# Self-attention: DVE's long operations on rows between the two scans of a step instead of behind both

## What was changed

Six operations of DVE, each on 1024 or 512 columns of rows in SBUF, are issued between `top(t, s, 0)` and `top(t, s, 1)` of their step; they were issued behind `top(t, s, 1)`. These are `low(0)` in step 1, `low(1)` in step 3, `rope_add(0)` in step 5, `normalise` in step 6, and `low_qk` (in the first pairs alone) and `rope_add(1)` in step 7. The shorter operations that read PSUM stay behind both. No other engine's program changes.

```diff
--- before.py
+++ after.py
@@ -1063,17 +1063,26 @@
                 def body(t, u):
                     for s in range(STEPS):
                         top(t, s, 0)
+                        if s == 1 and real(t + 1):
+                            low(0, t + 1, 1 - u)
+                        if s == 3 and real(t + 1):
+                            low(1, t + 1, 1 - u)
+                        if s == 5 and real(t + 2):
+                            rope_add(0, t + 2)
+                        if s == 6 and real(t - 1):
+                            normalise(t - 1, 1 - u)
+                        if s == 7 and split(t + 3):
+                            low_qk(t + 3)
+                        if s == 7 and real(t + 2):
+                            rope_add(1, t + 2)
                         top(t, s, 1)
                         if s == 0:
                             if real(t + 2):
                                 rope_cos(0, t + 2)
                             if real(t):
                                 combine(t, 1)
-                        if s == 1:
-                            if real(t):
-                                negated(t, 1)
-                            if real(t + 1):
-                                low(0, t + 1, 1 - u)
+                        if s == 1 and real(t):
+                            negated(t, 1)
                         if s == 2:
                             if real(t + 2):
                                 rope_cos(1, t + 2)
@@ -1082,8 +1091,6 @@
                         if s == 3:
                             if real(t + 2):
                                 rope_cos(2, t + 2)
-                            if real(t + 1):
-                                low(1, t + 1, 1 - u)
                             if real(t - 1):
                                 reciprocals(t - 1)
                         if s == 4:
@@ -1091,19 +1098,8 @@
                                 rope_cos(3, t + 2)
                             if real(t + 1):
                                 combine(t + 1, 0)
-                        if s == 5:
-                            if real(t + 1):
-                                negated(t + 1, 0)
-                            if real(t + 2):
-                                rope_add(0, t + 2)
-                        if s == 6:
-                            if real(t - 1):
-                                normalise(t - 1, 1 - u)
-                        if s == 7:
-                            if split(t + 3):
-                                low_qk(t + 3)
-                            if real(t + 2):
-                                rope_add(1, t + 2)
+                        if s == 5 and real(t + 1):
+                            negated(t + 1, 0)
 
                 low_qk(0)
                 low_v(0)
```

## The computation

```python
def _rope(x, sin, cos):
    xe, xo = x[..., ::2], x[..., 1::2]
    return jnp.stack((xe * c - xo * s, xe * s + xo * c), axis=-1).reshape(x.shape)

attn_in = _adaln(x, cond, ln1_w, ln1_b, g1_w, g1_b, b1_w, b1_b)
q = _heads(attn_in @ wq)
k, v = jnp.split(attn_in @ wkv, 2, axis=-1)       # then _heads of both
q, k = _rope(q, sq, cq), _rope(k, sk, ck)
sim = jnp.einsum('bhnd,bhmd->bhnm', q, k) * DH ** (-0.5)
a = jax.nn.softmax(sim, axis=-1)
o = jnp.einsum('bhnm,bhmd->bhnd', a, v)
x = o @ wo + bo + x
```

## Baseline

| | |
|---|---|
| median of 3 runs | 2387.76 us (2382.87 to 2391.87) |
| the profiled execution | 2384.38 us, span 2382.6 us, mean granted TensorE clock 0.964 |
| 400 to 1400 us of the span (self-attention, 21 pairs) | TensorE busy 983.82 us, DVE 753.77, ScalarE 477.85, GpSimd 892.41; granted clock 1.00 |

### Its profile

One profiled execution on the slowest core, in us unless ns is written; L12 is line 12 of the kernel. 1 busy time (PEld: TensorE's weight loads), 2 busy tenths in 40 slices (PEclk: granted clock), 3 DMA queues, 4 the chain that ended last, 5 costly groups with the idle time before them and its releaser, 6 DMA issues. The chain is left out here.

```text
span 2382.6 us, 34988 instructions
## 1 busy us (share of the span) xinstructions
PE 2176.8 (91%) x13356; PEld 1446.8 (61%) x13356; DVE 1659.9 (70%) x1749; ACT 1111.0 (47%) x1115; POOL 1755.3 (74%) x784
## 2 busy tenths in 40 slices
PE   5489999999999999999999999998596999597998
PEld 4345555555555555555555555553594888597888
DVE  5487877777777777777777777772594999596232
ACT  4234544445444444454445444544352656354544
POOL 8257888898889888988898889898244999353111
PEclk9699999999999999999999999999797999798999
DMA  4411211211121112111221121111552455440000
GB/s 138 150 62 41 85 50 63 80 63 45 63 72 63 54 54 81 60 48 63 72 63 54 55 80 63 46 37 36 199 192 92 166 178 174 173 176 35 18 26 26
DMA packets 127992, 196.62 MB, mean 83 GB/s; under 512 B 37041, under 2 KB 92081, under 8 KB 123505
## 3 DMA queue, kind: packets, MB, share of 16 engines
q1 hardware_dynamic: 127856, 194.77, 24.3%
HBM read 95.64 MB, written 47.71 MB: 60 GB/s over the span
## 5 line engine op out<-in xcount | busy, mean ns | idle before, releaser
L1132 POOL TENSOR_TENSOR sums<-sums,probs 128x1024 f32<-128x1024 f32 x384 | 990.3, 2579 | 172.0 <-ACT probs L925 147.4
L1016 DVE TENSOR_REDUCE maxima<-tops 128x2 f32<-128x1024 f32 x505 | 615.2, 1218 | 358.7 <-PE tops L861 358.7
L925 ACT ACTIVATE probs<-scores 128x2048 f32<-128x2048 f32 x256 | 480.6, 1877 | 535.3 <-PE scores L882 526.1
L896 PE MATMUL o_ps<-probs,v_tokens 128*64 128x512 f32 x2048 | 493.2, 602 | 0.0
L896 PEld LDWEIGHTS o_ps<-probs,v_tokens 128*64 128x64 f32 x2048 | 130.1, 136 | 253.3 <-issue 253.0
L861 PE MATMUL tops<-k_hi,q_hi 64*128 64x512 f32 x1010 | 226.8, 445 | 36.8 <-DVE maxima L1016 36.8
L878 PE MATMUL scores<-q_hi,k_hi 64*128 64x512 f32 x1024 | 202.9, 392 | 1.8 <-DVE maxima L1016 1.3
L878 PE MATMUL scores<-q_hi,k_lo 64*128 64x512 f32 x1024 | 203.1, 392 | 0.0
L878 PE MATMUL scores<-q_lo,k_hi 64*128 64x512 f32 x1024 | 202.5, 391 | 0.0
L1127 POOL TENSOR_TENSOR sums<-probs 128x1024 f32<-128x1024 f32 x64 | 158.0, 2469 | 11.4 <-ACT probs L925 11.4
L861 PEld LDWEIGHTS tops<-k_hi,q_hi 64*128 64x128 f32 x1010 | 95.2, 184 | 115.9 <-DVE maxima L1016 73.2
(11 more groups left out here) (188 smaller groups left out, 4892.9 us busy)
## 6 DMA issues: line engine op xcount, KB each, us to landing
q_rotated<-q_rows SPq DMA_DIRECT2D x64, 256.0 KB, 2.3
k_rotated<-k_rows SPq DMA_DIRECT2D x64, 256.0 KB, 4.0
divisor<-inv_d SPq DMA_DIRECT2D x64, 256.0 KB, 3.8
o_self<-o_raw SPq DMA_DIRECT2D x32, 512.0 KB, 2.9
po_o_raw<-o_self SPq DMA_DIRECT2D x16, 1024.0 KB, 4.8
ca_q_swapped<-ca_q_rows SPq DMA_DIRECT2D x64, 256.0 KB, 2.4
o_cross<-ca_o_sb SPq DMA_DIRECT2D x32, 512.0 KB, 3.1
pc_o_raw<-o_cross SPq DMA_DIRECT2D x16, 1024.0 KB, 4.8
```

The lines of the kernel that those rows point to most:

```text
L896: mm = nc.tensor.matmul(o_ps[head[h]], tokens[:, 2 * kp + j, dims], probs[s % 2][:, j, h], start=(s % 4 == 0 and j == 0), stop=(s % 4 == 3 ...
L925: nc.scalar.activation(probs[s % 2][:], scores[:], ACT.Exp, scale=SCALE).then_inc(s_exp.sem, 1)
L1016: nc.vector.tensor_reduce(maxima[:, qt // 4, j, :, qt % 4:qt % 4 + 1], scan_bank(p, n), AX.X, ALU.max) \
L1132: nc.gpsimd.tensor_tensor(sums[hf][:], sums[hf][:], probs[s % 2][:, j], ALU.add) \
```

## A guess before measuring

TensorE was taken to set the pace, its idle time before the scans being the possible gain: 32 x 0.77 = 24.6 us plus some 4 us from the first pairs, about 29 us off, giving 2359 us (range 2344 to 2384).

## On the chip

Change in run time: -1.2%.

The changed kernel took 2357.78 us, the median of 4 runs (2355.79 to 2362.26), against 2386.06 us for the kernel before, also of 4 (2382.87 to 2391.87). The ratio is 0.9882 with a 95% interval of 0.9868 to 0.9896: 28.3 us, or 1.2%, faster. The forecast was 2359 us.

What follows compares the result with a forecast made beforehand.

Steps and rivals of the forecast that it cites:

- the addition's 3.36 us: Step 5, DVE's queries' addition: read as a wait for GpSimd's operation under way, then 1.1 to 1.2 us of its own.
- start 0.7 us later: GpSimd's additions, after DVE's operation moves between the scans: they start 0.7 us later, with room.
- the short gap of step 5: Between step 5's two scans, filled only by a turn: the addition should take 1.2 us there and the second maxima lose nothing.
- strongest way to a slower kernel: Step 5: addition keeps 3.36 us, next scan 1.6 us late twice a pair, 78 us more, 2466 us; slower had chance 0.11.
- 24.6 us from the steady stall: TensorE's idle time before the scans, arising in step 6: 0.77 us once per pair, over 32 pairs.
- 4 us from the first pairs: The first pairs, where a sixth operation also moves: some 4 us more gained.
- the whole steady gain: TensorE's idle time before step 6's scan, after step 5's long addition ends late: 0.77 us per pair to be gained.
- Step 7's gap: Between step 7's two scans: some 4 us long, as in steps 3 and 6, holding the operation even with a wait.

## Review

### Why the prediction was right, and which steps of it were not

**The main cause.** In the steady part TensorE no longer waits for the row maxima ahead of its scans: that idle time fell from 36.8 to 8.0 us over the span, and the kernel from 2386.06 to 2357.78 us. One operation had made it, the addition that finishes the rotation of the queries. Behind both maxima of step 5 it met GpSimd's additions and took 3.36 us, which held up step 6's first maxima. Between the maxima it runs while GpSimd is still waiting for the exponentials, and takes 1.22 us. With this operation alone moved the kernel took 2367.11 us, 18.7 us less than before; with all the others moved and this one left it took 2423.29 us. With GpSimd's additions of that step cut to 32 of 1024 columns, and DVE's order as before, the wait ahead of the scans fell from 16.0 to 1.6 us between 400 and 1400 us of the span. That kernel took 2354.40 us, but half of its gain fell in the first pairs, so it is the wait and not the total that shows the cause.

**The time of a contended operation.** The prediction took the addition's 3.36 us as a wait for the GpSimd operation under way and then 1.1 to 1.2 us of work. The trace after bears it out: the same 32 additions took 1215 ns in the median with at most 2 ns more, where the median had been 3358 ns. The Trainium skill, page "SBUF — State Buffer", section "Who interferes with whom", says that a DVE instruction with two SBUF inputs contends with a GpSimd instruction that reads SBUF, that the pair of ports which they share is an exclusive lock, and that the order of issue decides which of them blocks. By that rule the trace agrees: before, the addition that met GpSimd's ended at 715.42 us, 1.1 us behind the end of GpSimd's operation at 714.34, and after, GpSimd's two additions took 5.35 us in place of 4.85, since DVE's was already running. The prediction had them start 0.7 us later; they kept their start and ended 0.5 us later. DVE's products that read one input from PSUM took 0.67 to 0.69 us each before and after, beside GpSimd or not.

**The place.** It was expected that the short gap of step 5, with little but the output products in it, would bear an operation of 1.2 us and not one of 3.4. It bears the first with 0.20 us to spare. With two more maxima put into that gap, 3.4 us of work in all, TensorE waited 1.43 us for the next scan and the kernel took 2414.76 us, 57 us more than the changed one. The prediction's strongest way to a slower kernel was that the addition keeps its 3.36 us in this gap, at 1.6 us for each late scan. With the two maxima in the addition's stead that price came out nearly so, 1.7 us a pair (48.53 against 46.81), but its condition, GpSimd at work at that moment, did not hold in the changed kernel.

**The sum.** Forecast were 24.6 us from the steady stall and 4 us from the first pairs, 28.6 in all; measured were 28.3. A pair went from 47.65 to 46.81 us. By the starts of DVE's `neg_max` products in the two traces, the changed kernel was 5.3 us ahead at 353 us of the old one, 26.0 us at 1569 us, and 27.8 us at the last of them: about 5, 21 and 2 us from the first, the middle and the last pairs. For the 4 us of the first pairs the prediction gave no working, and that they came out near 5 is luck. In the first pair the changed kernel fell behind: at 175 us of the old trace it was 4.8 us late, and TensorE had waited 3.0 us once, against 1.3 us before, for maxima that now came behind the keys' addition. It won 6.7 us back in the next stretch. There the old kernel's scan at 196.39 us had waited 2.74 us behind step 7's two operations, and after that wait the mean granted clock was 0.59 until 203.86 us. The stretch between two `neg_max` products took 30.18 us at a mean clock of 0.89, and 23.50 us at 1.00 in the changed kernel, without that wait.

**The step that failed.** The prediction put the whole steady gain on the addition: what can be gained is TensorE's idle time before the scans, 0.77 us a pair, which the addition makes, while the division only needs room. The addition alone shortens a pair by 0.49 us, from 47.65 to 47.16. The division of the output, if it stays behind both maxima, ends so late in step 7 that ScalarE's copy into the divisor's buffer and then TensorE's projection wait for it, 0.28 us in the steady part. Before the change this was hidden under the larger stall, with only the wait of ScalarE, 6.5 us in 21 times, to hint at it; TensorE waited for that copy 0.2 us in all. With the addition and the division moved a steady pair took 46.82 us, against 46.81 with all six. So two moves are needed for the whole steady gain, and the second pays only with the first: with the division alone moved the kernel took 2421.09 us, since directly behind maxima that are already late it holds up the next ones too.

**A smaller miss.** Step 7's gap was said to hold its operations even with a wait. In the first pairs it does not: the split of the weights and the keys' addition take 1.50 and 3.42 us there, and TensorE waits 0.59 us. Behind both maxima it waited 1.45 us at the same place in the kernel before, and 1.89 us with only the addition and the division moved, so the move still pays.

**What stays open.** The moves of the two low halves and the keys' operations were not tried one by one. The kernel with the addition and the division moved took 2363.79 us, but its interval (0.9882 to 0.9919) overlaps that of the changed kernel (0.9868 to 0.9896); that the remaining moves bring the last microseconds rests on one trace of each. There some 3 us of the difference lie in two stretches of 6.2 us at a mean granted clock of 0.72 and 0.73, each behind a wait of TensorE of 1.9 us in the first pairs; the same stretches took 4.64 us at a clock of 1.00 with the addition alone moved. Whether the clock falls there in every execution is not shown.

### What to carry to other kernels

Give a long operation the slot in which it meets least of the engine that it contends with, and measure the slot against its time there, not against the mean in the profile: here the same instruction took 3.36 us in one place, and 1.22 us in a place 3 us earlier. Before a stall is credited to one operation, look for the smaller wait just beneath it (here a buffer that could not yet be overwritten), which becomes the limit once the stall is gone. DVE's busy time is no guide to the gain: it fell by 60 us in a kernel that came out 1.6% slower. Nor does a total that comes out as forecast show that its parts did: look at the parts one by one, the first rounds apart from the steady ones.

### What was not expected of the hardware

GpSimd's multiplication by the sines shortened too, from 3374 to 2381 ns in the median for the queries, when DVE's subtraction of the low half of the keys moved away from its start, and DVE's fell from 2040 to 1215 ns. Each engine's recorded time held the wait for the other. In the trace of before (start, us, and duration, us) the subtraction ended at 703.52 us, 1.1 us behind the GpSimd addition that was running when it started, and the multiplication ended at 705.77, 2.3 us behind the subtraction:

```profile
700.05 2.39 POOL L1132 TENSOR_TENSOR sums<-sums,probs 128x1024 f32<-128x1024 f32 x1
...
701.48 2.04 DVE L1043 TENSOR_TENSOR k_lo<-k_rotated,k_hi 128x1024 fp32r<-128x1024 f32 x1
...
702.40 3.37 POOL L1120 TENSOR_TENSOR q_rotated<-q_rotated,sin 128x1024 f32<-128x1024 f32 x1
```

The durations (ns, min/median/max) of the multiplication from 400 to 1400 us, of the kernel before and of the changed one:

```profile
L1120 POOL TENSOR_TENSOR q_rotated<-q_rotated,sin x21: 3372/3374/3378, 416.5 to 1369.6; 128x1024 f32<-128x1024 f32 x21
```

```profile
L1116 POOL TENSOR_TENSOR q_rotated<-q_rotated,sin x22: 2378/2381/2381, 411.2 to 1394.2; 128x1024 f32<-128x1024 f32 x22
```
